# Pairwise feature products on one core: Gram products in 32-column quarters of the TensorE array, alternating with transposes in halves of a tile

## The diff under test

Each product of 128x100 becomes four, one for each of the four batch rows: 32 columns of weights and 25 streamed columns, whose result goes to the 32 partitions of PSUM that belong to the row. The unwanted cross blocks are no longer computed. A tile's products are now two halves of 64 small products, each filling 16 x 25 columns of one PSUM bank in the tile's own `gram_ps` buffer, and ScalarE moves a half with one copy over 128 partitions. The order on TensorE is now: transposes of 16 features of the next tile, half of the products, transposes of 10 features, the other half. The semaphore counts follow.

```diff
-    gchunks = QUAD // GCHUNK
-    PER_BANK = GCHUNK // 2
+    HALVES = 2
+    PER_BANK = QUAD // HALVES
...
-            def products(g, u, c):
+            def products(g, u, h):
...
-                pe.wait_ge(gram_moved[c % 2], START + (g * SLOTS + u) * (GC // 2) + c // 2)
-                for j in range(GCHUNK):
-                    q = c * GCHUNK + j
-                    n = NQUAD * NL
-                    at = gram_ps[c % 2][:, j // PER_BANK, (j % PER_BANK) * n:(j % PER_BANK + 1) * n]
-                    last = nc.tensor.matmul(at, emb[:, q, :, :].rearrange("d i f -> d (i f)"), emb[:, q, :, 0:NL], start=True, stop=True)
+                pe.wait_ge(gram_moved[u % 2], START + earlier(g, u) * HALVES + h)
+                for j in range(PER_BANK):
+                    q = h * PER_BANK + j
+                    for i in range(NQUAD):
+                        at = gram_ps[u % 2][i * QUAD:(i + 1) * QUAD, h, j * NL:(j + 1) * NL]
+                        last = nc.tensor.matmul(at, emb[:, q, i, :], emb[:, q, i, 0:NL], start=True, stop=True)
                 last.then_inc(gram_done[u % 2], 1)

             def group(g, last):
                 for u in range(SLOTS):
-                    for c in range(max(TC, GC)):
-
-                        if c < TC and not (last and u == SLOTS - 1):
-                            turn(g, u + 1, c)
-                        if c < GC:
-                            products(g, u, c)
+                    for h in range(HALVES):
+                        if not (last and u == SLOTS - 1):
+                            for c in range(h * TC // HALVES, (h + 1) * TC // HALVES):
+                                turn(g, u + 1, c)
+                        products(g, u, h)
...
-                for b in range(2):
-                    dve.wait_ge(gram_moved[b], START + (g * SLOTS + (u + 1)) * (GC // 2))
-
+                dve.wait_ge(gram_moved[u % 2], START + 1 + (earlier(g, u) + 1) * HALVES)
...
-                    for c in range(GC):
-                        act.wait_ge(gram_done[u % 2], START + earlier(g, u) * GC + (c + 1))
-                        if c == 0:
-
+                    for h in range(HALVES):
+                        act.wait_ge(gram_done[u % 2], START + earlier(g, u) * HALVES + (h + 1))
+                        if h == 0:
                             act.wait_ge(gram_read[u % 2], START + earlier(g, u))
-                        for i in range(NQUAD):
-                            part = slice(i * QUAD, (i + 1) * QUAD)
-                            src = gram_ps[c % 2][part, :, 0:PER_BANK * NQUAD * NL].rearrange(
-                                "g b (q i f) -> g b q i f", q=PER_BANK, i=NQUAD)[:, :, :, i, :]
-                            dst = gram[u % 2][part, :, c * GCHUNK:(c + 1) * GCHUNK].rearrange(
-                                "g f (b q) -> g b q f", b=2)
-                            last = nc.scalar.copy(dst, src)
-                        last.then_inc(gram_moved[c % 2], 1)
+                        src = gram_ps[u % 2][:, h, 0:PER_BANK * NL].rearrange("g (q f) -> g q f", q=PER_BANK)
+                        dst = gram[u % 2][:, :, h * PER_BANK:(h + 1) * PER_BANK].rearrange("g f q -> g q f")
+                        nc.scalar.copy(dst, src).then_inc(gram_moved[u % 2], 1)
```

More of the change, by code:

```diff
@@ L29 @@
 TCHUNK = 8
-GCHUNK = 8
 BANK = 512
@@ L47, in interactions_kernel @@
     tchunks = [(f, min(TCHUNK, NF - f)) for f in range(0, NF, TCHUNK)]
-    gchunks = QUAD // GCHUNK
-    PER_BANK = GCHUNK // 2
-    TC, GC = len(tchunks), gchunks
-    assert TC % 2 == 0 and GC % 2 == 0
+    TC = len(tchunks)
+    HALVES = 2
+    PER_BANK = QUAD // HALVES
+    assert TC % 2 == 0 and PER_BANK * NL <= BANK
     sparse_t = sparse.rearrange("(t p) n -> t p n", p=P)
@@ L183, in gather @@
                 if c == 0:
-                    dve.wait_ge(gram_done[u % 2], START + earlier(g, u) * GC)
+                    dve.wait_ge(gram_done[u % 2], START + earlier(g, u) * HALVES)
                 dve.wait_ge(turned, (g * SLOTS + u) * TC + (c + 1))
@@ L217, in _ @@
             for i in range(2):
-                act.sem_inc(gram_moved[i], START)
+                act.sem_inc(gram_moved[i], START + 1)
             with act.Fori(0, groups) as g:
                 for u in range(SLOTS):
-                    for c in range(GC):
-                        act.wait_ge(gram_done[u % 2], START + earlier(g, u) * GC + (c + 1))
-                        if c == 0:
+                    for h in range(HALVES):
+                        act.wait_ge(gram_done[u % 2], START + earlier(g, u) * HALVES + (h + 1))
+                        if h == 0:
                             act.wait_ge(gram_read[u % 2], START + earlier(g, u))
-                        for i in range(NQUAD):
-                            part = slice(i * QUAD, (i + 1) * QUAD)
-                            src = gram_ps[c % 2][part, :, 0:PER_BANK * NQUAD * NL].rearrange(
-                                "g b (q i f) -> g b q i f", q=PER_BANK, i=NQUAD)[:, :, :, i, :]
-                            dst = gram[u % 2][part, :, c * GCHUNK:(c + 1) * GCHUNK].rearrange(
-                                "g f (b q) -> g b q f", b=2)
-                            last = nc.scalar.copy(dst, src)
-                        last.then_inc(gram_moved[c % 2], 1)
+                        src = gram_ps[u % 2][:, h, 0:PER_BANK * NL].rearrange("g (q f) -> g q f", q=PER_BANK)
+                        dst = gram[u % 2][:, :, h * PER_BANK:(h + 1) * PER_BANK].rearrange("g f q -> g q f")
+                        nc.scalar.copy(dst, src).then_inc(gram_moved[u % 2], 1)
         @block.gpsimd
```

## The computation

```python
B = sparse_features.shape[0]
emb = sparse_features.reshape(B, 26, 128)
gram = jnp.einsum('bfd,bgd->bfg', emb, emb)
interactions = gram[:, _IU, _JU]      # _IU, _JU = np.triu_indices(26, k=1): 325 pairs
return jnp.concatenate([sparse_features, interactions, dense_features], axis=1)
```

## Baseline

| | |
|---|---|
| time, median of 3 | 1303.47 us |
| span of the profiled execution | 1301.8 us |
| TensorE products and transposes busy | 1275.4 us (98%), 11520 records |
| weight loads busy | 1269.9 us (98%), 11520 |
| VectorE busy | 629.1 us (48%), 642 |
| ScalarE busy | 1048.4 us (81%), 2064 |
| GpSimd busy | 438.8 us (34%), 3206 |
| moved by DMA | 466.13 MB, mean 358 GB/s |

### Its profile

One profiled execution on the slowest core, in us unless ns is written; L12 is line 12 of the kernel. 1 busy time (PEld: TensorE's weight loads), 2 busy tenths in 40 slices (PEclk: granted clock), 3 DMA queues, 4 the chain that ended last, 5 costly groups with the idle time before them and its releaser, 6 DMA issues.

```text
span 1301.8 us, 31898 instructions
## 1 busy us (share of the span) xinstructions
PE 1275.4 (98%) x11520; PEld 1269.9 (98%) x11520; DVE 629.1 (48%) x642; ACT 1048.4 (81%) x2064; POOL 438.8 (34%) x3206
## 2 busy tenths in 40 slices
PE   7999999999999999999999999999999999999994
PEld 7999999999999999999999999999999999999994
DVE  4445545544544454455445445544554455455441
ACT  4888888888888888888888888888888888888884
POOL 1333333333333343333333333333333333333333
PEclk9999999999999999999999999999999999999997
DMA  9799999999999999999999999999999999999965
GB/s 394 291 356 377 359 354 382 364 374 359 363 372 365 369 366 367 366 360 375 365 367 364 361 383 353 376 364 351 380 361 376 358 366 369 365 371 364 371 259 189
DMA packets 53520, 466.13 MB, mean 358 GB/s; under 512 B 4352, under 2 KB 20736, under 8 KB 20736
## 3 DMA queue, kind: packets, MB, share of 16 engines
q1 hardware_dynamic: 53504, 465.91, 93.5%
HBM read 226.49 MB, written 247.79 MB: 364 GB/s over the span
## 4 chain that ended last, share of the span: by engine, by line
PE 97%; DMA 1%; ACT 1%; POOL 0%; DVE 0%; issue 0%; ACTq 0%; POOLq 0%; DVEq 0%
PE gram_ps L156 69%; PE turned_ps L141 28%; DMA row_buf<-sparse_dram 1%; ACT gram L232 1%; POOL row_buf L252 0%; DVE emb_t L187 0%; DVE gram_rows L195 0%; ACTq L58 0%; POOLq L58 0%; ACTq L219 0%; DVEq L194 0%; POOLq L249 0%
## 5 line engine op out<-in xcount | busy, mean ns | idle before, releaser
L232 ACT COPY gram<-gram_ps 32x200 f32<-32x200 f32 x2048 | 1027.9, 502 | 211.7 <-PE gram_ps L156 188.6
L156 PE MATMUL gram_ps<-emb_t 128*128 128x100 f32 x8192 | 989.5, 272 | 0.4 <-ACT gram L232 0.4
L156 PEld LDWEIGHTS gram_ps<-emb_t 128*128 128x128 f32 x8192 | 954.8, 192 | 5.3 <-ACT gram L232 4.1
L252 POOL COPY row_buf<-gram_rows 128x25 f32<-128x25 f32 (+24 forms) x3200 | 438.1, 202 | 850.1 <-DVE gram_rows L195 850.1
L187 DVE COPY emb_t<-turned_ps 128x1024 f32<-128x1024 f32 (+1 forms) x512 | 507.8, 1011 | 196.8 <-PE turned_ps L141 196.8
L141 PE MATMUL turned_ps<-ident,row_buf 128*128 128x128 f32 x3328 | 448.2, 273 | 8.9 <-DMA row_buf<-sparse_dram 7.9
L141 PEld LDWEIGHTS turned_ps<-ident,row_buf 128*128 128x128 f32 x3328 | 382.1, 145 | 9.2 <-issue 7.8
L195 DVE STREAM_TRANSPOSE gram_rows<-gram 128x800 f32<-128x800 f32 x128 | 129.5, 1012 | 460.6 <-ACT gram L232 460.6
L232 ACT ACT_TABLE_LOAD x16 | 20.5, 1283 | 26.6 <-PE gram_ps L156 26.6
L207 DVE MEMSET emb_t<- 128x768 f32 x2 | 1.4, 698 | 1.3 <-PEq L265 1.2
L242 POOL TENSOR_SCALAR_AFFINE_SELECT ident<-ident 128x128 f32<-128x128 f32 x1 | 0.3, 293 | 1.8 <-DVE emb_t L207 1.8
## 6 DMA issues: line engine op xcount, KB each, us to landing
out_dram<-row_buf SPq DMA_DIRECT2D x128, 1826.5 KB, 6.8
row_buf<-sparse_dram SPq DMA_DIRECT2D x128, 1664.0 KB, 10.4
out_dram<-dense_dram SPq DMA_DIRECT2D x16, 512.0 KB, 13.0
```

The lines of the kernel that those rows point to most:

```text
L156: last = nc.tensor.matmul(at, emb[:, q, :, :].rearrange("d i f -> d (i f)"), emb[:, q, :, 0:NL], start=True, stop=True)
L232: last = nc.scalar.copy(dst, src)
L252: last = nc.gpsimd.tensor_copy(row_buf[:, u, at:at + NL - f], gram_rows[u % 2][:, f, f + 1:NF])
```

## Forecast, written ahead of the run

The prediction took TensorE to bound the old kernel and the transfers the new one: 1217 us of queue 1 plus 15 to 40 us idle gives 1232 to 1257, plus a little, 1260 us; range 1235 to 1410.

## Timing with the edit

Change in run time: +32.5%.

The new kernel takes 1727.22 us (median of four runs, 1722.38 to 1730.28) against 1303.49 us: 1.325 times the time before, 95% interval 1.3225 to 1.327. The prediction was 1260 us, faster.

A forecast was written before the change was run, and what follows sets the result against it.

The forecast's parts named there:

- TensorE binds before the change, paced by 128-column weight loads at 110 ns a record: Old kernel's TensorE: never rests mid-run; products and transposes both take 0.109 to 0.110 us a record, sharing a 128-column weight load.
- Small products overlap, 15 to 22 ns a record: TensorE's products: loads and products of neighbouring column quarters overlap, so 256 records take 3.8 to 5.6 us a tile.
- quarters that don't overlap: TensorE's products: if a 32-column load takes 27.5 ns without overlap, a tile's products cost 7.04 us again.
- A few tenths of a microsecond a tile for changing the array's shape: TensorE, between transposes and small products: a few tenths of a us a tile, added to products and 2.85 us of transposes.
- TensorE needs 7 to 9 us a tile, so the transfers bind, at 1232 to 1257 us: Whole kernel: TensorE falls under today's 10.17 us a tile, leaving the transfers as the limit.
- The size of the transfers' floor: Transfer queue 1: busy 1217 us as before, plus 15 to 40 us idle for filling, last tile and gaps.
- The strongest way to the other side: TensorE's small products: fixed cost or unhidden load, 40 ns a record, 13.1 us a tile, about 1680 us; slower given 0.35.

## Afterwards

### Why the prediction failed

The main cause: the change gives TensorE 564 instructions a tile instead of 180, so that its loop body of 8 tiles grows from 92 to 289 KB and is no longer kept. In every iteration it is loaded anew through the transfer engines, in blocks of 256 instructions (128 records, each with its weight load), 4.93 MB in all instead of 0.18 MB. TensorE works on a block for 3.6 us on average (1020 us for 282 blocks), and the blocks start 5.7 us apart. It stands still, with no semaphore or data to wait for, for 683 us of 1728 us. With the same products in the same order, but 2 tiles in the body (72 KB), which read the features from two fixed buffers that ScalarE fills, the kernel took 1219.1 us, 6.6% less than before; with 8 tiles and nothing else different 1711.5 us.

The steps, one by one:

- TensorE binds before the change, paced by 128-column weight loads at 110 ns a record. That TensorE bound the kernel is shown by the old trace and by the gain with the short body. That the load was the pace fits all rows but was not tested apart.
- Small products overlap, 15 to 22 ns a record. Right in kind, and too cautious: with 2 tiles in the body 128 records start and end within 1.28 us at 2.4 GHz, 10 ns each, where the prediction had 27.5 ns for quarters that don't overlap. A tile's products fall from 7.04 to 2.56 us.
- A few tenths of a microsecond a tile for changing the array's shape. Right: in the new kernel at 2.4 GHz a run of 10 transposes lasts 1.25 us until the next product starts (615.44 to 616.69 us) and one of 16 lasts 1.90 us (618.10 to 620.00 us), where 0.109 us each would give 1.09 and 1.74 us. That is 0.16 us a run and 0.3 us a tile. The trace puts it at the two ends: the first transpose takes some 0.16 us and the last some 0.20 us from its start to the next.
- TensorE needs 7 to 9 us a tile, so the transfers bind, at 1232 to 1257 us. This is the step that failed. TensorE did work 8.0 us a tile (1020 us over 128 tiles), but a tile took 13.5 us, since it stood still for 5.3 us of them (683 us over 128). The sum took every instruction as being there when the engine is ready for it; it had terms for weights, columns and shape, none for getting four times the product instructions to the engine. The clue stood in the page before: its part on the queues showed 0.18 MB loaded for 23,040 instructions of TensorE, hence a body that was kept, and the diff multiplied that body by three. How much TensorE keeps stood in no row, so the clue was to a question and not to its answer.
- The size of the transfers' floor was off, too. With the short body (2 tiles) the transfers do bind: their queue was busy 94.9% of 1221 us, 1159 us, and not the 1217 us carried over from before. Busy time of a transfer queue is no fixed amount of work: the same 465.91 MB took 5% less of it.
- The strongest way to the other side, a fixed cost of 40 ns for a small product, gave 1680 us. It came near the measured time for a reason that the runs rule out: the products cost 10 ns.
- No step had the clock. In the new kernel the granted clock is 0.724 on average, against 0.994 before; in stretches at 1.2 GHz 16 transposes take 3.67 us, and 1.97 us at 2.4 GHz. TensorE's busy time is 1020 us, and 855 us with the short body. Of the 507 us between the two profiled spans this is 165 us, and 342 us is less idle time. Part of the 165 us may be hidden behind the loading of the next block; that was not taken apart.

Why a block comes late is shown in part. With the data cut to a twelfth the kernel took 1206.8 us, 520 us less. Its blocks start 3.8 us apart, and TensorE's idle time is 342 us less; the other 182 us between the profiled spans is busy time at a higher clock (0.914). So contention with the data lengthens the round of a block. But TensorE still stands still for 346 us with nearly idle transfer engines: the block's own round is enough to hold it. What that round consists of, and why no block is asked for earlier, stays open. The old kernel with its body unrolled to 369 KB loads 1.56 MB and takes 1319.3 us, 1.2% more: with a block lasting 14 us the loading hides, and only the two jumps back cost, 5.7 and 5.8 us.

The Trainium skill, Runtime: NRT & Kernel Launch, section Instruction fetch mechanics, gives TensorE 128 KiB for instructions in blocks of 16 KiB, first in, first out. The runs agree: packets of 16 KB, a body of 92 KB kept, one of 144 KB loaded whole again (5.69 MB, 1797.5 us). The same section says that crossing a block is mostly hidden. Here that holds for the old products between jumps and not for the small ones, where TensorE stands still for 683 of 1728 us.

### What to carry to other kernels

Before splitting matmuls, count the instructions of the engine's loop body: each record of TensorE and each weight load came to 64 bytes here, and a float32 product has two of each. Here 92 KB was free, and 144 KB and more was loaded again in each iteration. That cost time where 256 instructions ran faster than a block came (3.8 us on nearly idle transfer engines, 5.7 us beside the data), and little where they took 14 us. If the split is worth having, shorten the body first, here with two staging buffers filled by an idle engine; and when unrolling a long loop, look at the instruction queue's bytes and at "issue" in the chain.

### What the hardware did that was not expected

- Small products in the four column quarters of the array run at 10 ns a record at 2.4 GHz (128 in 1.28 us), each with its own 32-column weight load. The old records, of 128 columns of weights, took 110 ns. The Trainium skill, TensorEngine Tiling (Array Packing), section Instruction Overhead, puts about 60 cycles on each matmul; by the trace a whole record of these small products takes 24 cycles (1.28 us x 2.4 GHz / 128), so the measurement goes ahead of the page here.
- A body that is a little too long is loaded whole again, and a shorter one that doesn't fit is worse than a longer one: 1797.5 us with 4 tiles, 1711.5 us with 8, each measured once. The likely reason is that each jump back costs over 7 us (8.70 us in the one shown), and there are 30 instead of 14. With the data cut to a twelfth the gap at a jump was 3.4 to 4.0 us.
- Blocks of instructions come 3.8 us apart on nearly idle transfer engines (36 GB/s), although one packet takes 1.1 us.
